# Sorting 20,000 edges: both ends of an edge in one float32 number, place one-hots from two engines, moves only in the second linear

**Profiler page.** The page is one execution under the profiler, slowest core; times in us unless marked ns, Lnnn a source line. Parts: engine busy times, 40 slices in busy tenths (PEclk is TensorE's granted clock), DMA queues, the critical chain, the costliest instruction groups (busy, mean ns, idle before and its releaser), DMA issues.

```text
span 3292.4 us, 42278 instructions
## 1 busy us (share of the span) xinstructions
PE 2717.4 (83%) x13325; PEld 2175.4 (66%) x13325; DVE 2131.1 (65%) x4344; ACT 1310.7 (40%) x2605; POOL 721.6 (22%) x903
## 2 busy tenths in 40 slices
PE   5979999669899745779998999688867797887998
PEld 3446666565788634678888999547544454766998
DVE  7988888883565436888768677657554335765232
ACT  0036666550566411566556556327120100543110
POOL 4968888300456312000000000200000000000000
PEclk8989999879999875899999999788977898997999
DMA  9601010331222211766656566510000101002120
GB/s 316 207 28 35 29 35 29 97 82 62 46 40 40 24 20 38 263 238 230 211 190 222 185 212 216 189 39 1 15 13 34 44 0 72 15 1 87 58 86 23
DMA packets 72665, 310.35 MB, mean 94 GB/s; under 512 B 22856, under 2 KB 23293, under 8 KB 67258
## 3 DMA queue, kind: packets, MB, share of 16 engines
q1 hardware_dynamic: 51616, 272.78, 26.0%
q0 software_dynamic: 20816, 34.51, 3.3%
HBM read 260.52 MB, written 46.70 MB: 93 GB/s over the span
## 4 chain that ended last, share of the span: by engine, by line
PE 63%; DVE 17%; DMA 9%; issue 5%; ACT 3%; POOL 2%; SPq 0%; POOLq 0%; DVEq 0%; ACTq 0%
PE PS L798 12%; PE PS L878 10%; PE PS L1125 8%; PE PS L925 7%; PE PS L1022 6%; DMA logits<-lgr,key 6%; PE PS L1024 3%; PE PS L911 2%; DVE w1s L2075 2%; PE PS L1043 1%; POOL logits L691 1%; PE PS L1045 1%; PE PS L1044 1%; PE PS L1106 1%; DVE w2s L2080 1%
## 5 line engine op out<-in xcount | busy, mean ns | idle before, releaser
L798 PE MATMUL PS<-large_rows,turned 125*128 x1448 | 547.2, 380 | 67.6 <-issue 27.5
L798 PE MATMUL PS<-small_rows,turned 125*128 x1448 | 499.3, 348 | 0.0
L691 POOL DMA_INDIRECT logits<-lgr,key x362 | 361.9, 1000 | 338.6 <-DVE lgr L1716 180.1
L1022 PE MATMUL PS<-urowsT,w1s 128*128 128x384 f32 (+2 forms) x1164 | 372.0, 382 | 58.0 <-issue 23.3
L878 PE MATMUL PS<-WB,XT 128*125 128x384 f32 (+1 forms) x1120 | 390.7, 511 | 23.5 <-DMA WB<-in_L_gnn_Wos 12.4
L798 PEld LDWEIGHTS PS<-large_rows,turned 125*128 125x128 f32 x1448 | 277.3, 192 | 151.7 <-issue 136.7
L878 PEld LDWEIGHTS PS<-WB,XT 128*125 128x125 f32 x1120 | 215.6, 194 | 191.4 <-issue 40.7
L1024 PE MATMUL PS<-urowsT,w1s 128*128 128x192 f32 (+2 forms) x1164 | 305.8, 263 | 6.5 <-issue 6.5
L925 PE MATMUL PS<-F,PT 125*125 125x96 f32 (+3 forms) x1500 | 288.8, 345 | 18.2 <-ACT PT L1313 8.2
L1022 PEld LDWEIGHTS PS<-urowsT,w1s 128*128 128x128 f32 x1164 | 232.2, 199 | 90.4 <-issue 55.3
L798 PEld LDWEIGHTS PS<-small_rows,turned 125*128 125x128 f32 x1448 | 277.1, 191 | 8.5
(11 more groups left out here) (336 smaller groups left out, 4988.3 us busy)
## 6 DMA issues: line engine op xcount, KB each, us to landing
XN<-in_L_ffn_w SPq DMA_DIRECT2D x98, 769.0 KB, 4.3
PB<-in_L_ffn_w SPq DMA_DIRECT2D x97, 768.0 KB, 5.6
WB<-node_ids SPq DMA_DIRECT2D x44, 512.0 KB, 4.4
logits<-NEG SPq DMA_DIRECT2D x8, 1367.2 KB
WB<-logits SPq DMA_DIRECT2D x5, 2187.5 KB
slot_rows<-NEG POOLq DMA_DIRECT2D x13, 768.0 KB, 56.7
slot_outs<-NEG POOLq DMA_DIRECT2D x12, 768.0 KB, 93.0
C<-in_L_ffn_expert_w SPq DMA_DIRECT2D x8, 1152.0 KB, 5.4
```

What stands on the lines that cost most here:

```text
L691: pool.indirect_dma_start(out=table, out_offset=bass.IndirectOffsetOnAxis(ap=key[:, i:i + 1], axis=0), in_=lgr[:, i % EU, 0:HEADS[g]["h"]] ...
L798: mm = pe.matmul(out, ohT[i % 3][:, (1 - side) * P:(2 - side) * P], part[side][:, bass.ds(c, 1), a:b].rearrange("p o n -> p (o n)"), start ...
L1022: pe.matmul(both(q % 2, columns), w1s[:, g % 2, 0, w:w + P], urowsT2[:, :, k * TU:k * TU + columns], start=k == 0, stop=False)
```

**Starting point.**

| what | before |
|---|---|
| time, median of 3 runs | 3289.95 us (3289.65 to 3310.66) |
| time of the profiled execution | 3294.22 us, span 3292.4 us |
| PE busy | 2717.4 us (83%) |
| DVE busy | 2131.1 us (65%) |
| ACT busy | 1310.7 us (40%) |
| POOL busy | 721.6 us (22%) |
| chain of waits, whole span | PE 63%, DVE 17%, DMA 9%, issue 5%, ACT 3%, POOL 2% |
| mean granted TensorE clock | 0.898 |

**Reference program.**

```python
fs = (x @ Ws + bs).reshape(-1, H, D)          # 625 nodes, D*H = 768
fd = (x @ Wd + bd).reshape(-1, H, D)
e = jax.nn.leaky_relu(fs[src] + fd[dst], 0.2) # src, dst: 20,000 numbers from 0 to 624
logits = jnp.einsum('ehd,hd->eh', e, attn)
m = jax.ops.segment_max(logits, dst, num_segments=N)
ex = jnp.exp(logits - m[dst])
denom = jax.ops.segment_sum(ex, dst, num_segments=N)
alpha = ex / denom[dst]
out = jax.ops.segment_sum(alpha[:, :, None] * fs[src], dst, num_segments=N)
```

**Modification.** The two ends of an edge become one number, `dst * 1024 + src + 1025`, kept in float32. A move then needs one value operation of 184 columns on VectorE in place of two, and one matmul of 184 float32 columns (with a float32 one-hot) in place of one of 368 float16 columns. After the moves the two ends are taken apart again. GpSimd builds the place one-hots of the even tiles in one operation each; ScalarE those of the odd tiles in two, as `Relu(1 - Abs(place - iota))`. Eight buffers replace sixteen. No moves lie between tiles of the first linear any more; after each tile of the second come 32. ScalarE rounds a tile of each table between its batches of one-hots.

```diff
-NB = 16
+NB = 8
+BATCH = 32
@@ GpSimd
-                for t in range(ET):
+                for t in range(0, ET, 2):
                     wait(pool, s_pm, t - NB + 1)
-                    pool.tensor_scalar(ohq[t % NB], iota16, place_in[:, t:t + 1], None, ALU.is_equal).then_inc(s_q, 1)
+                    pool.tensor_scalar(ohq[t % NB], iota16, place_in[:, t:t + 1], None, ALU.is_equal)\
+                        .then_inc(s_q[0], 1)
@@ TensorE
                 for t in range(a, min(b, ET)):
-                    pe.wait_ge(s_q, t + 1)
+                    pe.wait_ge(s_q[t % 2], t // 2 + 1)
                     pe.wait_ge(s_val, t + 1)
-                    pe.matmul(PS[:, 0, 0:2 * EW], ohq[t % NB], ohv[t % NB], start=t == 0, stop=t == ET - 1)\
+                    pe.matmul(PS[:, 0, 0:EW], ohq[t % NB], ohv[t % NB], start=t == 0, stop=t == ET - 1)\
                       .then_inc(s_pm, 1)
...
-            linear(0, lambda t: bucket_offsets() if t == 1 else move_edges(NB * (t - 2), NB * (t - 1)) if t else None)
-            linear(1, lambda t: move_edges(NB * (T + t - 2), NB * (T + t - 1)))
-            move_edges(NB * (2 * T - 2), ET)
+            linear(0, lambda t: bucket_offsets() if t == 1 else None)
+            linear(1, lambda t: move_edges(BATCH * t, BATCH * (t + 1)))
@@ ScalarE
+            def round_tables(g, between=None):
+                for t in range(T):
+                    round_table(g, 0, [(1, t)])
+                    if t >= 2:
+                        round_table(g, 1, [(0, t - 1)])
+                    if between:
+                        between(t)
+                round_table(g, 1, [(0, T - 1), (2, 0)])
+
+            def place_gap(t):
+                wait(act, s_q[1], t // 2 - 1)
+                act.activation(qgap[t // 2 % 2], iota16, ACT.Abs, bias=place_in[:, t:t + 1], scale=-1.0)\
+                   .then_inc(s_qg, 1)
+
+            def place_onehots(a, b):
+
+                if a == 0:
+                    act.wait_ge(s_place, 1)
+                    place_gap(1)
+                for t in range(a + 1, min(b, ET), 2):
+                    if t + 2 < ET:
+                        place_gap(t + 2)
+                    act.wait_ge(s_qg, t // 2 + 1)
+                    wait(act, s_pm, t - NB + 1)
+                    act.activation(ohq[t % NB], qgap[t // 2 % 2], ACT.Relu, bias=ones[:, 0:1], scale=-1.0)\
+                       .then_inc(s_q[1], 1)
...
-            round_tables(0)
+            round_tables(0, lambda t: place_onehots(BATCH * t, BATCH * (t + 1)))
@@ VectorE
-                dve.tensor_scalar(src1, idf[:, 0, 0:ET], 1.0, None, ALU.add)
-                dve.tensor_scalar(dst1, idf[:, 1, 0:ET], 1.0, None, ALU.add)
+                link(dve.scalar_tensor_tensor(out=ends_in, in0=idf[:, 1, 0:ET], scalar=1024.0, in1=idf[:, 0, 0:ET],
+                                              op0=ALU.mult, op1=ALU.add))
+                dve.tensor_scalar(ends_in, ends_in, 1025.0, None, ALU.add)
...
                 for t in range(a, min(b, ET)):
                     wait(dve, s_pm, t - NB + 1)
-                    dve.tensor_scalar(ohv[t % NB][:, 0:EW], tile_at[:], tile_of[:, t:t + 1], dst1[:, t:t + 1],
-                                      ALU.is_equal, ALU.mult)
-                    dve.tensor_scalar(ohv[t % NB][:, EW:2 * EW], tile_at[:], tile_of[:, t:t + 1],
-                                      src1[:, t:t + 1], ALU.is_equal, ALU.mult).then_inc(s_val, 1)
+                    dve.tensor_scalar(ohv[t % NB], tile_at[:], tile_of[:, t:t + 1], ends_in[:, t:t + 1],
+                                      ALU.is_equal, ALU.mult).then_inc(s_val, 1)
...
-                dve.tensor_scalar(idf[:, 0, :], PS[:, 0, EW:EW + ES], 1.0, None, ALU.subtract)
-                link(dve.tensor_scalar(idf[:, 1, :], PS[:, 0, 0:ES], 1.0, None, ALU.subtract))
+                link(dve.tensor_scalar(pad, PS[:, 0, 0:ES], 512.0, 1.0 / 1024, ALU.subtract, ALU.mult))
+                link(dve.tensor_scalar(pad, pad, ROUND, None, ALU.add))
+                link(dve.tensor_scalar(pad, pad, ROUND, None, ALU.subtract))
+                dve.tensor_scalar(idf[:, 1, :], pad, 1.0, None, ALU.subtract)
+                link(dve.scalar_tensor_tensor(out=keyf, in0=pad, scalar=-1024.0, in1=PS[:, 0, 0:ES],
+                                              op0=ALU.mult, op1=ALU.add))
+                link(dve.tensor_scalar(idf[:, 0, :], keyf, 1.0, None, ALU.subtract))
...
-                if t:
-                    edge_values(NB * (t - 1), NB * t)
...
-                    edge_rows(1, 0, 1, lambda t: edge_values(NB * (T + t - 1), NB * (T + t)))
-                    edge_values(NB * (2 * T - 1), ET)
+                    edge_rows(1, 0, 1, lambda t: edge_values(BATCH * t, BATCH * (t + 1)))
```

More of the change, by code:

```diff
@@ L248, in build @@
         in_bucket, tiles_in, upto, until, lead, ends = [Fz[:, 2700 + 32 * k:2700 + 32 * k + NQ] for k in range(6)]
[L249 to L253, removed]
+        tile_of, place_in, ends_in = [F[:, k, GW:GW + ET] for k in range(3)]
+        ohq = [O[:, b, GW:GW + P] for b in range(5)] + [F[:, 4, GW:GW + P], PTz[:, 0:P], PTz[:, P:2 * P]]
+        ohv = [Wz[:, D + EW * b:D + EW * (b + 1)] for b in range(NB)]
+        qgap = [PTz[:, 2 * P + 64 * b:2 * P + 64 * (b + 1)].bitcast(F16) for b in range(2)]
         block_at = Wz[:, D:D + 2 * ES].rearrange("p (k t) -> p k t", k=2)
@@ L315, in build @@
         s_place = sem("edge_places_ready")
-        s_q = sem("place_onehots_ready")
+        s_q = [sem(f"place_onehots{k}_ready") for k in range(2)]
+        s_qg = sem("place_gaps_ready")
         s_val = sem("tile_values_ready")
@@ L355, in build @@
         s_tg = sem("turned_gaps_ready")
-        s_hi = sem("table_rows_rounded")
+        s_hi = [sem(f"table{k}_rows_rounded") for k in range(2)]
         s_lo = sem("table_rows_split")
@@ L1228, in round_table @@
                         act.wait_ge(s_linp, 2 * T * (2 * g + k))
[L1229 to L1233, removed]
+                    act.copy(large[side][:, t, :], (F, O)[side][0:R, t, 0:GW]).then_inc(s_hi[side], 1)
+            def round_tables(g, between=None):
[21 more added lines that the diff above has]
+                       .then_inc(s_q[1], 1)
             def turned_targets():
@@ L1663, in mask_end, with split_rows_of @@
                 link(dve.tensor_tensor(mask(), off, mask(), ALU.subtract))
-            def split_rows_of(g, side, t, order):
-                dve.wait_ge(s_hi, 2 * T * g + order + 1)
+            def split_rows_of(g, side, t):
+                dve.wait_ge(s_hi[side], T * g + (t or T if side else t + 1))
                 dve.tensor_tensor(little[side][:, t, 0:GW], (F, O)[side][0:R, t, 0:GW], large[side][:, t, :].bitcast(F32),
@@ L1690, in edge_rows @@
                     if side:
-                        split_rows_of(g, 0, t, t)
+                        split_rows_of(g, 0, t)
                         if t >= 2:
-                            split_rows_of(g, 1, t - 1, T + t - 2)
+                            split_rows_of(g, 1, t - 1)
                     if between:
@@ L1696, in edge_rows @@
                 if side:
-                    split_rows_of(g, 1, T - 1, 2 * T - 2)
-                    split_rows_of(g, 1, 0, 2 * T - 1)
+                    split_rows_of(g, 1, T - 1)
+                    split_rows_of(g, 1, 0)
             def whole_rows(g):
```

**After the run.** About level: a run takes 0.28% more time than it did.

| what | before | after |
|---|---|---|
| time, median of 42 runs each | 3296.31 us | 3306.02 us |
| ratio to before, 95% interval | | 1.0028 (1.0019 to 1.0037) |
| span of the profiled execution | 3292.4 us | 3300.1 us |
| last move ends, from the span's start | 186.7 us | 197.6 us |
| first matmul of the loop over sorted tiles | 201.05 us | 214.01 us |

A forecast was written before the change was run, and what follows sets the result against it. VectorE was taken to bound the sort before; the change makes the second linear's tiles serial. Last move at 188 against 187, some 1.5 us for taking ends apart and 2 to 4 us of waits: +6 us, 3296 us, range 3281 to 3315.

The forecast's parts named there:

- What bounds the sort before: Sort, 76 to 187 us of the kernel before: VectorE, busy 109.73 of 111 us, is the bound.
- each of its tiles becomes serial: Second linear: 8.0 us of linear, about 4 us of VectorE's rows, then 32 moves, without overlap.
- The rival that the float32 moves are dear: TensorE's moves: 0.7 us instead of 0.35, 157 add 55 us, 3345 us; chance of slower by over 1% 0.08.
- The price of a move: Sort: VectorE about 0.3 us, TensorE 0.32; per two tiles GpSimd 0.68, ScalarE 0.75; some 45 us off VectorE.
- The step of the sum that was short: End of the sort: first linear ends near 76 us, then 5 x 23 less 3 us; last move 188 against 187.
- the forecast's own terms: Up to the first batch: first linear ends near 76 us, then 8.0 us of linear, about 4 of rows.
- the 3 us taken off: Second linear's five periods of 23 us: 3 us less for shorter first tiles and a last batch of 29.
- its 11 us a batch: Second linear: 32 moves after each tile, with buffers filled ahead, take about 11 us.
- Taking the ends apart: Behind the moves: separating the two ends of the edges again adds some 1.5 us.
- Waits between four engines: Hand-overs between the four engines: they add 2 to 4 us more.
- its main term: Sort: the last move ends at 188 us, against 187 before.

**Why the prediction was nearly right, and where its sum was short.**

The forecast was a small loss, 3296 us against 3290, within 1%; the measured ratio was 1.0028, a loss of 9 us where 6 had been forecast.

**What bounds the sort before.** The forecast said VectorE. Between 76 and 187 us of the kernel before it was busy 109.73 of 111 us. Right.

**The main cause: the halved work was given back by its placement.** The forecast said that with moves only in the second linear, each of its tiles becomes serial: linear, then VectorE's rows, then 32 moves, since VectorE makes no value before its rows are done and TensorE works in order. The trace after shows this: TensorE waited 3.88 to 4.76 us before each of the five batches, 22.0 us in all, and VectorE's busy share fell from 99% to 63%. A run that only let VectorE prepare eight values of each batch before the rows, with the same work on every engine, cut these waits to 9.7 us and started the loop behind the sort 18.5 us earlier; its ratio to the kernel before was 0.9980, against 1.0028. With the moves put back between the tiles of both linears, and all else as changed, TensorE was busy 88.7 of 88.7 us in the middle of the sort and the ratio was 0.9976. And the placement alone, put into the kernel before, cost 1.65% (47.2 us at the start of the loop). So where the moves overlap, the packed numbers, the shared one-hots and the eight buffers together start the loop 7.8 us earlier than before; the placement turns this into a start 13.0 us later.

**The rival that the float32 moves are dear.** The forecast's other way out was 0.7 us for a float32 move in place of 0.35, and 3345 us. It did not come about: a move took 0.31 us, its weight loads running under the matmuls. TensorE does need more for a move than before: two instructions of about 0.155 us in place of one of 0.16 us (16 moves in 2.58 us, with their values ready), some 23 us over 157 moves. Its weight loads also took longer, 190 ns for 128x128 float32 against 98 ns for float16. The Trainium skill, "TensorE: Matmul & The Clock Gate", section "Weight-path perf modes", says that the fast weight load serves weights that are not float32; the two durations agree with that in direction. The longer moves limit the gain once TensorE is the bound, but they do not make the loss: two kernels with the same float32 moves beat the kernel before, by little (intervals 0.9963 to 0.9997 and 0.9960 to 0.9993).

**The price of a move.** Forecast: 0.3 us on VectorE and 0.32 us on TensorE, and for every two moves 0.68 us on GpSimd and 0.75 us on ScalarE. Measured: 10.37/32 = 0.324 us, 0.31 us, 0.71 us (the mean of GpSimd's largest group of one-hots) and 0.72 us. All near. VectorE was relieved of some 39 us, 157 x (0.57 - 0.324), where 45 had been forecast.

**The step of the sum that was short: the last move, put at 188 us against 187 before, ended at 197.6 against 186.7.** Of the 9.6 us that are missing, 2.3 lie ahead of the first batch. It began at 90.3 us, where the forecast's own terms give 88 (76 for the first linear, 8 of linear, 4 of rows); TensorE had restarted the linear at half clock (0.50 from 67.6 to 72 us) behind a wait of 4.87 us. The other 7.3 us lie between there and the last move, 107.3 us where 100 had been reckoned:

- Four batches took 11.7 us each in place of 11, and the last, of 29 moves, 10.7 us in place of 10: 3.6 us.
- The waits before the last three batches were 4.76 us in place of 4: some 2 us.
- Of the 3 us taken off for shorter first tiles and a last batch of 29, the last batch gave 1 us, counted above. The shorter first tiles gave next to nothing here: the only wait of theirs in this stretch was 3.88 us in place of 4. That is 2 us more.

Behind the first item is the clock. At the full clock 32 moves take 32 x 0.311 = 10 us; the batches took 1.7 to 1.8 us more than that, nearly 9 us in all. In the first 3.2 to 4.2 us of each batch the mean granted clock was between 0.50 and 0.61, and (1 - clock) times these stretches adds up to 8.2 us. The forecast had no term for the clock; its 11 us a batch held about 1 us more than the 10 and so covered some 5 of them unawares. The Trainium skill, "TensorE: Matmul & The Clock Gate", section "HAM oscillation — how this bites in real kernels", describes a kernel that re-enters half rate in every round of its loop because it waits in each; the five openings here agree.

**The small terms, and luck.** Taking the ends apart was put at 1.5 us and took 1.2 us more. "Waits between four engines", 2 to 4 us, did not show: beyond the 22.0 us for VectorE's values no wait of TensorE's moves is in the trace. Together the forecast had the loop behind the sort 6 us later, and it was 13.0 us later. The measured time, 9 us (6 to 12 by the interval of the ratio), lies between. Where the other 4 us went cannot be told from single profiled executions, so that the total came so near is in part luck: its main term was out by 10 us.

**What to carry to other kernels.**

When work on the bounding engine is halved, look in the same breath at the order: an engine that works in order and must first do its own rows, and then feed another, makes a relay, and each hand-over can cost the whole of what used to be hidden. Here VectorE's rows of 3.3 to 4.2 us became waits of 3.88 to 4.76 us. Eight buffers filled before the rows, a change of two lines, were worth 16 us, twice what the packing and the shared one-hots brought at the old placement (8 us). And count a restart after each wait: behind pauses of some 4 us TensorE worked its first 3.2 to 4.2 us at a mean clock of 0.50 to 0.61, so five pauses cost 22 us of waiting and some 8 more of slow moves.

**What the runs showed of the hardware that was not expected.**

- TensorE's clock can stay down while it hardly stops. In the kernel before, with its moves in the second linear only, TensorE waited 4.07 us and then took a float16 move of 368 columns every 0.57 us, busy 14.46 of 17.60 us. The granted clock was 0.50 for all of the 17.60 us, and each matmul took 0.466 us in place of 0.319 us; it was still 0.50 in the first 2 us of the linear behind.
- Moves as sparse as these did not bring a full clock down. With all one-hots from GpSimd a float32 move (two matmuls) came every 0.60 us, and the clock, 0.59 in the batch's first 4.2 us, was 1.00 from 98.2 to 107.4 us. In the kernel before it was 1.00 from 86.2 to 137.8 us, though the last moves of each batch there came 0.60 us apart. In both the clock was full when the sparse moves began, so no run tells whether the state before, the spacing or the type of the operands makes the difference.
- After pauses of the same length the clock was not always the same: behind 3.88 us it was 0.60 and 0.69 for the next 2.8 and 2.5 us, behind 4.76 us 0.58, 0.50 and 0.54 for the next 2.8 to 3.4 us. Behind pauses of 1.4 to 2.3 us the same ten instructions took 1.80 us (full clock) in the first, second and fourth batch, but 2.50 us in the third (0.69) and 3.37 us in the fifth (0.51).
- A float32 move of 184 columns cost TensorE 0.31 us, its two loads of 128x128 float32 weights (190 ns each in the trace) included, so they ran under the matmuls.
